# A post-norm attention and feed-forward layer: its loop over token groups written out in full

## The chip, the cores and the metric

The kernel runs on one core of a Trainium2 chip. The metric is the device time of one execution in microseconds (us). The core has five instruction queues that run side by side and meet only at semaphores: TensorE (PE; its weight loads are shown as PEld), VectorE (DVE), ScalarE (ACT), GpSimd (POOL) and SyncE (SP), which here issues every data transfer.

## The reference

The input is 4 sequences of 1024 tokens of width 512, so 4096 tokens. Attention has 16 heads of width 32, one shared key and value head, a rotary embedding on half of each head and a causal window of 128 tokens. The feed-forward part has an inner width of 1536 and weights rounded to fp8.

```python
q, k, v = x @ Wq, x @ Wk, x @ Wv            # rope on q and k
attn = softmax(q @ k.T * scale + window_mask)
x = layernorm(x + (attn @ v) @ Wo + bo)
gate = silu((x @ fp8(gate_w)) * gate_scale)
up = (x @ fp8(up_w)) * up_scale
x = layernorm(x + ((gate * up) @ fp8(down_w)) * down_scale)
```

## The kernel before

The tokens are worked on in groups of 256 (`T`), two tiles of 128, so there are 16 groups (`GROUPS`). A group goes through some hundred named steps. On PE these are: XT turns the input, KV and Q are projections, KT and QT turn the keys and queries, S.a.r makes the scores of four heads of tile a, PT turns probabilities, PV and WO make and project the attention output, X1T turns the normalised rows, G.i and U.i make block i of gate and up, DN.i adds block i to the down projection. The other engines have their own steps with like names; XB on POOL (line 996) adds the bias of a new group to its input, PM on DVE (line 867) masks probabilities. On SP, LD loads a group (lines 454 and 455), ST stores one (line 499).

The order of steps on each engine is written out by hand. `FIRST` holds the steps of the start, where groups 0, 1 and part of 2 are worked on and the weights are rounded. `ORDER` holds one pass: it contains every step of a group once, spread over three ages. Pass n runs the steps of age 0 for group n, of age 1 for group n - 1 and of age 2 for group n - 2 (`AGES` = 3). So in a steady pass each engine does the work of one whole group. A pass on PE begins at G.5 of the oldest group and ends with S.1.0 of the newest.

Line 409 holds a hardware loop (`eng.Fori`), one on each engine, that carries passes 4 to 15 as 6 iterations of two passes (`PAIRS` = 6, `BEFORE` = 4). Pass 3 ahead of it and passes 16 and 17 behind it, where only older groups are left, are written out (`peeled`). Two passes stand in one iteration because several buffers alternate with the parity of the group.

Each step gets its group as a pair `(reg, off)`. In written-out code `reg` is None and the semaphore value in `wait` (lines 296 and 298) and the place of a transfer are constants. In the loop `reg` is the register that counts iterations, and both are worked out from it:

```python
if reg is not None:
    assert at > 0
    eng.wait_ge(sem, reg * (2 * per) + at)
elif at > 0:
    eng.wait_ge(sem, at)
```

Of the kernel before, what the change touches and what calls it, by code (L numbers as in the profile page):

```python
# [36 lines left out]
D = 512  # L37
# [7 lines left out]
T = TILES * P  # L45
# [98 lines left out]
RAMP = 3  # L144
# [34 lines left out]
def steps_of(text):  # L179

    steps = []
    for word in text.split():
        name, at = word.split(":")
        name, *args = name.split(".")
        steps.append((int(at), (name, *map(int, args))))
    return steps


def order_of(engine):

    return steps_of(ORDER[engine])
# [3 lines left out]
AGES = 1 + max(age for engine in ORDER for age, _ in order_of(engine))  # L195


def layer_kernel(nc, x, wq, wk, wv, wo, bo, gate_w, up_w, down_w, gate_s, up_s, down_s, rows, ident_d, seen_d, out):
    TOKENS = x.shape[0]
    GROUPS = TOKENS // T  # L200

    BEFORE = AGES + 1
    PAIRS = (GROUPS - BEFORE) // 2
    assert TOKENS % T == 0 and PAIRS > 0 and x.shape[1] == D

    with ExitStack() as ctx:
        def sb(name, shape, dt=F32):
# [188 lines left out]
        def run(eng, name, step):  # L396

            order = order_of(name)

            def peeled(n):  # L400
                for age, s in order:
                    if 0 <= n - age < GROUPS:
                        step(s, (None, n - age))

            for group, s in steps_of(FIRST[name]):
                step(s, (None, group))
            for n in range(RAMP, BEFORE):
                peeled(n)
            with eng.Fori(0, PAIRS) as j:
                for n in (BEFORE, BEFORE + 1):  # L410
                    for age, s in order:
                        step(s, (j, n - age))
            for n in range(BEFORE + 2 * PAIRS, GROUPS + AGES - 1):
                peeled(n)

        def chunk_src(k):
# [19 lines left out]
        def _(sp):  # L436
# [57 lines left out]
            def store_y(g):  # L494
# [4 lines left out]
                sp.dma_start(out_t[:, bass.ds(first, TILES), :], x1[:, off % 2, :, :]).then_inc(y_out[off % 2][0], 16)  # L499

            run(sp, "sync", step)
            sp.wait_ge(y_out[0][0], 16 * ((GROUPS + 1) // 2))
            sp.wait_ge(y_out[1][0], 16 * (GROUPS // 2))

        @block.tensor
        def _(pe):
# [159 lines left out]
            pe.wait_ge(scale_gu_in[0], 16 * 2)  # L666
            nc.tensor.transpose(gu[:, 0, 0, 0:2 * IC], scale_in, ident[0:2 * IC, 0:2 * IC]).then_inc(scales_t[0], 1)
            run(pe, "tensor", step)

        @block.scalar  # L670
        def _(act):
# [96 lines left out]
            step(("SW", 1), (None, 0))  # L768
            act.wait_ge(zeroed[0], 1)
            run(act, "scalar", step)  # L770

        @block.vector
# [328 lines left out]
```

## Time and profile before

| | |
|---|---|
| time, median of 3 runs | 1155.62 us (1153.6 to 1157.07) |
| the profiled execution's own time | 1145.59 us |
| its span, first to last instruction | 1143.8 us |
| PE busy | 1052.3 us, 92% of the span |
| DVE busy | 874.6 us, 76% |
| ACT busy | 718.4 us, 63% |
| POOL busy | 583.0 us, 51% |
| granted TensorE clock, mean | 0.969 of full |

Busy time is the time in which an engine has an instruction in work; the engines overlap, so these don't add up to the span. Register, branch and semaphore instructions belong to an engine's sequencer and are not counted as busy. An engine that sits idle for "issue" waited for nothing that the profile can show.

### The profile page before, as it was taken

What the parts mean: (1) busy time and instruction counts of PE and PEld (TensorE: products, weight loads), DVE (VectorE), ACT (ScalarE), POOL (GpSimd) and SP (SyncE); (2) the same over time, 40 slices, a digit from 0 to 9 for tenths busy, and PEclk for the clock granted to TensorE, in tenths of its full rate; (3) what the DMA queues carried; (4) which work ended last, traced back from release to release, by engine and by line L of the source; (5) the groups of instructions that cost most, each with busy time, mean ns of one, the idle gap of its engine ahead of it and who ended that gap; (6) DMA issues with size and microseconds to landing.
All of it is one profiled execution on the core that took longest, in us unless ns stands there. A gap on an engine that the chain in (4) does not pass through costs nothing.

```text
span 1143.8 us, 23733 instructions
## 1 busy us (share of the span) xinstructions
PE 1052.3 (92%) x7969; PEld 852.7 (75%) x7969; DVE 874.6 (76%) x1665; ACT 718.4 (63%) x2029; POOL 583.0 (51%) x738
## 2 busy tenths in 40 slices
PE   3456898999999989998999999999999999999996
PEld 3344676787888778887778778888778878887875
DVE  5788898869787777868778776978778776877864
ACT  3776785656666755756566565666667566666622
POOL 4877785626444363635336363644537354444632
PEclk9587999999999999999999999999999999999999
DMA  5412200100001010100001010000101010010000
GB/s 177 123 56 76 66 1 1 40 1 20 22 1 40 1 42 1 40 1 21 22 1 40 1 42 2 19 22 2 42 1 40 1 42 1 1 40 1 20 20 19
DMA packets 30529, 31.78 MB, mean 28 GB/s; under 512 B 6680, under 2 KB 19376, under 8 KB 30384
## 3 DMA queue, kind: packets, MB, share of 16 engines
q1 hardware_dynamic: 30384, 29.98, 8.2%
q8 instruction: 74, 1.21, 0.4%
q14 instruction: 71, 0.58, 0.2%
HBM read 21.59 MB, written 8.39 MB: 26 GB/s over the span
## 4 chain that ended last, share of the span: by engine, by line
PE 38%; issue 30%; POOL 18%; DVE 9%; DMA 2%; ACT 2%; POOLq 1%; SPq 0%; DVEq 0%; ACTq 0%
POOL prob L1030 6%; PE gu L647 6%; PE gu L648 6%; PE down L661 5%; POOL hid_lo L1039 5%; PE turned L614 4%; PE pair L582 3%; POOL q_part L1024 2%; DMA out<-x 2%; POOL rstd L966 2%; PE pair L570 2%; POOL rstd L968 2%; PE turned L510 2%; PE turned L512 2%; PE turned L511 2%
## 5 line engine op out<-in xcount | busy, mean ns | idle before, releaser
L1039 POOL TENSOR_TENSOR hid_lo<-mlp_tmp,hid_hi 128x256 fp32r<-128x256 f32 x192 | 142.7, 746 | 249.9 <-ACT hid_hi L765 249.5
L1030 POOL TENSOR_TENSOR prob<-prob,recip 128x512 f32<-128x512 f32 x128 | 142.6, 1119 | 156.4 <-DVE recip L855 156.1
L732 ACT ACTIVATE prob<-prob,top 128x128 f32<-128x128 f32 x512 | 198.0, 390 | 21.8 <-DVE top L850 21.8
L647 PE MATMUL gu<-x1t_hi,gate_q 128*128 128x256 f16 x768 | 179.7, 274 | 19.1 <-issue 13.2
L647 PE MATMUL gu<-x1t_hi,up_q 128*128 128x256 f16 x768 | 180.4, 275 | 0.0
L648 PE MATMUL gu<-x1t_lo,up_q 128*128 128x256 f16 x768 | 180.2, 275 | 0.0
L648 PE MATMUL gu<-x1t_lo,gate_q 128*128 128x256 f16 x768 | 178.8, 273 | 0.0
L661 PE MATMUL down<-down_q,hid_hi 128*128 128x512 f32 x384 | 164.2, 428 | 1.0 <-POOL hid_lo L1039 1.0
L661 PE MATMUL down<-down_q,hid_lo 128*128 128x512 f32 x384 | 152.7, 398 | 0.0
L847 DVE COPY_PREDICATED prob<-seen_q,pair 128x512 f32<-128x512 uint8 x128 | 94.1, 735 | 68.8 <-ACT prob L726 67.2
L759 ACT ACTIVATE mlp_tmp<-gu,half_g 128x256 f32<-128x256 f32 x192 | 89.8, 468 | 86.6 <-PE gu L648 73.3
L726 ACT ACTIVATE prob<-pair,pos 128x512 f32<-128x512 f32 x128 | 87.6, 685 | 57.0 <-PE pair L582 55.1
L1024 POOL TENSOR_TENSOR q_part<-q_part 128x1024 f32<-128x1024 f32 x32 | 76.1, 2377 | 85.9 <-ACT q_part L706 85.9
L867 DVE TENSOR_TENSOR ptc<-pt,seen_h 128x1024 f16<-128x1024 f16 x128 | 106.6, 835 | 16.9 <-issue 15.1
L739 ACT ACTIVATE pt<-turned 128x512 f16<-128x512 f32 x128 | 75.6, 590 | 63.8 <-PE turned L595 63.6
L765 ACT ACTIVATE hid_hi<-mlp_tmp 128x256 fp32r<-128x256 f32 x192 | 79.0, 413 | 58.2 <-DVE mlp_tmp L915 50.7
L647 PEld LDWEIGHTS gu<-x1t_hi,gate_q 128*128 128x128 bf16 x768 | 75.1, 98 | 41.7 <-issue 22.1
L582 PE MATMUL pair<-k_stack,q_stack 128*128 128x256 f32 x512 | 91.5, 302 | 11.9 <-DVE prob L847 10.4
L582 PEld LDWEIGHTS pair<-k_stack,q_stack 128*128 128x128 f32 x512 | 73.6, 194 | 34.0 <-DVE prob L847 22.6
L909 DVE SCALAR_TENSOR_TENSOR mlp_tmp<-mlp_tmp,gu 128x256 f32<-128x256 f32 x192 | 78.5, 409 | 24.5 <-ACT mlp_tmp L759 24.4
L860 DVE SCALAR_TENSOR_TENSOR pt<-turned,pt 128x512 f16<-128x512 f32 x128 | 87.6, 684 | 12.6 <-ACT pt L739 12.6
L732 ACT ACTIVATION_READ_ACCUMULATOR prob<-prob,top 128x1 f32 x512 | 97.1, 190 | 0.0
(110 smaller groups left out, 2473.0 us busy)
## 6 DMA issues: line engine op xcount, KB each, us to landing
xin<-in_L_attn_x SPq DMA_DIRECT2D x16, 512.0 KB, 3.2
out<-x SPq DMA_DIRECT2D x16, 512.0 KB, 2.8
stage<-in_L_ffn_gate_w SPq DMA_DIRECT2D x12, 256.0 KB, 3.1
stage<-in_L_ffn_up_w SPq DMA_DIRECT2D x12, 256.0 KB, 3.4
stage<-in_L_ffn_down_w SPq DMA_DIRECT2D x12, 256.0 KB, 2.6
prob<-in_L_attn_Wq SPq DMA_DIRECT2D x1, 1024.0 KB, 7.9
prob<-in_L_attn_Wo SPq DMA_DIRECT2D x4, 256.0 KB, 6.2
pos<-const_rows SPq DMA_DIRECT2D x16, 49.0 KB, 2.9
```

What stands on the lines that cost most here:

```text
L582: last = nc.tensor.matmul(pair[:, n // 2, (n % 2) * 2 * P:(n % 2 + 1) * 2 * P], q_stack[:, HQ * r + n, :], keys, start=True, stop=True)
L647: nc.tensor.matmul(gu[:, i % 2, u, :], w[:, i, c, :], x1t_hi[:, c, :], start=(c == 0), stop=False)
L648: last = nc.tensor.matmul(gu[:, i % 2, u, :], w[:, i, c, :], x1t_lo[:, c, :], start=False, stop=(c == DC - 1))
L661: last = nc.tensor.matmul(down[:, a, :], part[:, i % HID, a * P:(a + 1) * P], down_q[:, i, :], start=(i == 0 and n == 0), stop=(i == IC - ...
L726: nc.scalar.activation(prob_of[a][:, HQ * r:HQ * r + HQ, :], scores[:, :, 0, :], ACT.Identity, bias=pos[:, par, a, ROW - 1:ROW]).then_inc( ...
L732: last = nc.scalar.activation(prob_of[a][:, h, :], prob_of[a][:, h, :], ACT.Exp, bias=top[:, h:h + 1], accum_out=total_of[a][:, h:h + 1])
L759: nc.scalar.activation(tanh_t[:, i % 2, :], gu[:, i % 2, 0, :], ACT.Tanh, scale=half_g[:, i:i + 1]).then_inc(tanh_done[0], 1)
L847: nc.vector.copy_predicated(p4, seen_q[:].unsqueeze(1).broadcast_to([P, HQ, P]), scores[:, :, 1, :]).then_inc(s_merged[0], 1)
L867: nc.vector.tensor_tensor(ptc[:, r, :, :, :].rearrange("p u h n -> p (u h) n"), pt[:, r, :, :, :].rearrange("p u h n -> p (u h) n"), seen_ ...
L1024: nc.gpsimd.tensor_tensor(q_part_lo, q_rot.unsqueeze(2).broadcast_to([P, H, 2, HD]), q_part_hi, ALU.subtract).then_inc(q_split[0], 1)
L1030: nc.gpsimd.tensor_tensor(p4, p4, recip_of[a][:, HQ * r:HQ * r + HQ].unsqueeze(2) .broadcast_to([P, HQ, P]), ALU.mult).then_inc(normalised ...
L1039: nc.gpsimd.tensor_tensor(hid_lo[:, i % HID, :], hid_t[:, i % 2, :], hid_hi[:, i % HID, :].bitcast(F32), ALU.subtract).then_inc(hid_split[ ...
```

## The change

The loop is gone. Passes 3 to 17 are all written out by the same `peeled`, on all five engines. The order of the steps, the buffers and the arithmetic stay. `FIRST`, `ORDER`, `wait` and every step function are the same text; only the case in which `reg` is a register is never met any more.

```diff
-    BEFORE = AGES + 1
-    PAIRS = (GROUPS - BEFORE) // 2
-    assert TOKENS % T == 0 and PAIRS > 0 and x.shape[1] == D
+    assert TOKENS % T == 0 and GROUPS >= AGES and x.shape[1] == D
...
             for group, s in steps_of(FIRST[name]):
                 step(s, (None, group))
-            for n in range(RAMP, BEFORE):
-                peeled(n)
-            with eng.Fori(0, PAIRS) as j:
-                for n in (BEFORE, BEFORE + 1):
-                    for age, s in order:
-                        step(s, (j, n - age))
-            for n in range(BEFORE + 2 * PAIRS, GROUPS + AGES - 1):
+            for n in range(RAMP, GROUPS + AGES - 1):
                 peeled(n)
```

The program grows by this: PE's listing goes from 2051 rows to 5318 (alike neighbours share a row), ACT's from 559 to 1161.

PE, before, at the end of the loop's two passes: the last PT and S of the pass, the loop's register step and its branch, and behind it G.5 of the first pass after the loop.

```order
L296 REGISTER_ALU
L582 MATMUL pair<-k_stack,q_stack 128x256 x4
L409 REGISTER_ALU
L409 COMPARE_AND_BRANCH
L647 MATMUL gu<-x1t_hi,gate_q 128x256
L648 MATMUL gu<-x1t_lo,gate_q 128x256
```

PE, changed, at the same place (the end of pass 5; line numbers are 8 lower in the changed kernel):

```order
L587 MATMUL turned<-ident,prob 128x128 x4
L574 MATMUL pair<-k_stack,q_stack 128x256 x4
L639 MATMUL gu<-x1t_hi,gate_q 128x256
L640 MATMUL gu<-x1t_lo,gate_q 128x256
```

The register step and the branch are gone, and G.5 of the next pass stands directly behind the scores. The matrix instructions are the same.

ACT, before, where the loop begins (pass 4); ISA rows are register instructions too, and the names in brackets are the semaphores waited for:

```order
L726 ACTIVATE prob1<-pair,pos 128x512 [waits pt_full,s_full]
L765 ACTIVATE hid_hi<-mlp_tmp 128x256 [waits down_done,hid_done]
L409 UNCONDITIONAL_BRANCH
L409 ISA
L296 REGISTER_ALU [waits gu_full]
L759 ACTIVATE mlp_tmp<-gu,half_g 128x256 [waits silu_done]
L296 REGISTER_ALU
L296 REGISTER_ALU [waits gu_full]
L759 ACTIVATE mlp_tmp<-gu,half_g 128x256 [waits silu_done]
```

ACT, changed, at the same place:

```order
L718 ACTIVATE prob1<-pair,pos 128x512 [waits pt_full,s_full]
L757 ACTIVATE hid_hi<-mlp_tmp 128x256 [waits down_done,hid_done]
L751 ACTIVATE mlp_tmp<-gu,half_g 128x256 [waits silu_done,gu_full] x2
L718 ACTIVATE prob1<-pair,pos 128x512 [waits pt_full,s_full]
L724 ACTIVATE prob1,total1<-prob1,top 128x128 [waits max_done]
```

Each wait of the loop has a register instruction ahead of it that works out its value; in the changed kernel the waits stand on the work instructions themselves, for the same semaphores and in the same order. DVE, POOL, PE and SP change in the same way.

## Rows read from the trace of the kernel before

**Rows 1.** The page: busy time of each engine, and granted TensorE clock in 40 slices.

```profile
PE 1052.3 (92%) x7969; PEld 852.7 (75%) x7969; DVE 874.6 (76%) x1665; ACT 718.4 (63%) x2029; POOL 583.0 (51%) x738
...
PEclk9587999999999999999999999999999999999999
```

**Rows 2.** Busy time by stretch, from one group's first XT on PE to another's; columns named in the row.

```profile
core 0: us, PE busy (x) PEld busy (x) DVE busy (x) ACT busy (x) POOL busy (x), PEclk, DMA share, GB/s
229.60:293.50 63.90, 63.63 (x500) 52.26 (x499) 49.96 (x100) 41.64 (x123) 31.19 (x41) 1.00 0.05 19
357.40:425.90 68.50, 65.44 (x500) 53.04 (x499) 52.01 (x100) 41.76 (x123) 31.14 (x41) 0.98 0.06 19
489.80:558.40 68.60, 65.28 (x500) 52.98 (x499) 52.02 (x100) 41.77 (x123) 31.15 (x41) 0.98 0.05 18
622.30:688.60 66.30, 63.80 (x500) 52.16 (x499) 49.89 (x100) 41.77 (x123) 31.29 (x41) 1.00 0.06 19
752.50:818.80 66.30, 63.62 (x500) 52.18 (x499) 49.88 (x100) 41.75 (x123) 31.29 (x41) 1.00 0.06 19
882.70:950.40 67.70, 65.22 (x500) 53.40 (x499) 49.90 (x100) 41.78 (x123) 31.26 (x41) 0.97 0.06 19
950.40:1014.30 63.90, 63.61 (x499) 52.18 (x498) 50.01 (x100) 41.70 (x123) 31.19 (x41) 1.00 0.05 18
229.60:1014.30 784.70, 768.68 (x5977) 629.02 (x5976) 603.80 (x1189) 500.79 (x1465) 374.43 (x492) 0.99 0.06 19
```

**Rows 3.** Line 409, the loop's branches: engine, count, shortest/median/longest in ns, first and last start.

```profile
L409 PEldq COMPARE_BRANCH  x6: 79/3365/3784, 406.6 to 1063.5; - x6
L409 DVEq COMPARE_BRANCH  x6: 55/63/63, 407.9 to 1064.8; - x6
L409 ACTq COMPARE_BRANCH  x6: 40/45/45, 407.9 to 1064.9; - x6
L409 POOLq COMPARE_BRANCH  x6: 40/45/45, 411.6 to 1067.7; - x6
```

**Rows 4.** Timeline of PE: the first G.5 matmul behind the 2nd and 6th branch; idle in brackets.

```profile
542.99 0.28 PE L647 MATMUL gu<-x1t_hi,gate_q 128*128 128x256 f16 x1 [2.95 <-issue]
...
1064.83 0.28 PE L647 MATMUL gu<-x1t_hi,gate_q 128*128 128x256 f16 x1 [0.30 <-DVE mlp_tmp L915]
```

**Rows 5.** Waits of the whole span that ended with no releaser: total, times, longest.

```profile
DVE ptc L867 <- issue: 15.1, 5, 3.1
...
PE gu L647 <- issue: 13.2, 5, 3.0
...
ACT mlp_tmp L759 <- issue: 13.0, 5, 2.7
```

**Rows 6.** Busy time by stretch, behind the 2nd and the 3rd jump (columns as in rows 2).

```profile
544.00:548.00 4.00, 3.63 (x16) 2.45 (x14) 3.97 (x3) 0.76 (x2) 3.40 (x2) 0.57 0.03 10
676.50:680.50 4.00, 4.00 (x52) 2.31 (x50) 3.63 (x7) 2.43 (x10) 3.51 (x2) 1.00 0.01 4
```

**Rows 7.** The same view: the part of pass 3 behind XT, and of pass 4.

```profile
229.60:279.00 49.40, 49.40 (x378) 41.10 (x377) 38.27 (x79) 31.19 (x88) 21.14 (x25) 1.00 0.00 1
293.50:342.90 49.40, 49.40 (x378) 41.00 (x377) 38.34 (x79) 31.22 (x88) 21.09 (x25) 1.00 0.01 1
```

**Rows 8.** The same view: from PV in pass 15 to PV in pass 16.

```profile
1004.20:1068.10 63.90, 63.60 (x503) 52.25 (x505) 49.90 (x100) 41.71 (x122) 31.18 (x42) 1.00 0.05 19
```

**Rows 9.** Line 296, register instructions that work out the values of waits.

```profile
L296 DVEq ALU_OP  x360: 40/40/52, 280.7 to 1062.0; - x180
L296 ACTq ALU_OP  x354: 35/35/38, 280.2 to 1061.5; - x177
L296 PEldq ALU_OP  x312: 32/32/42, 280.2 to 1062.2; - x156
```

**Rows 10.** Transfer queue of PE's instructions: packets, MB, share; whole span, 293.5:357.4, 406:414.

```profile
q8 instruction: 74, 1.21, 0.4%
...
q8 instruction: 3, 0.05, 0.3%
...
q8 instruction: 2, 0.03, 1.8%
```

## The prediction, made before the changed kernel ran

> **What bounds the kernel now.** I read the page first. It puts PE far ahead of the others, 92% of the span against 76% for DVE, and the granted clock is at its full level nearly throughout behind the start [rows 1]. Shares over a whole span hide what a change in one place is worth, so next I cut the span at the first XT matmul on PE of each group. Between two such starts lies exactly one group's work: the same 500 matmuls each time, give or take one record. The reader is to see that there are only two kinds of stretch [rows 2]. Seven of the twelve from 229.6 to 1014.3 us take 63.9 us (two of them are shown), and PE is busy for 63.6 of it: there PE is the bound, with 0.3 us to spare. The other five are all shown; they take 68.5, 68.6, 66.3, 66.3 and 67.7 us for the same instructions. They come at every second group, from 357.4 us on.
>
> Then the loop's own line. Of six branches on PE the longest took 3784 ns and the median one 3365, while the shortest, 79 ns, is the last one, at 1063.5 us, which doesn't jump back [rows 3]. The first of the five that do is at 406.6 us, and a loop of two passes puts one into every second stretch from there on: into the long ones. On the timeline the matmul behind such a branch finds PE idle for 2.95 us with no releaser, and behind the last branch for 0.30 us, for VectorE [rows 4]. All five together are 13.2 us on PE; DVE and ACT show such a wait at the first instruction of the pass too, five times each, although their branches take 63 ns at most [rows 3, 5]. So at each jump back PE, DVE and ACT stand without instructions for about 3 us. PE, the bound, was running nearly without a gap until then, so it can't catch up: its stop goes into the time.
>
> **The change part by part.**
>
> *The five jumps.* Direct from the stretches: 784.7 us for twelve groups, of which 12 x 63.9 = 766.8 would be needed without a jump. The excess is 17.9 us (4.6 + 4.7 + 2.4 + 2.4 + 3.8) [rows 2]. It comes apart as follows. The idle PE time is 13.2 us, less 0.3 us a jump that is there without one as well, so 13.2 - 1.5 = 11.7 us [rows 4, 5]. The rest, 6.2 us, is what comes later: behind the 2nd jump the granted clock was 0.57 over 4 us, the mean of stretches at 2.4 and at 1.2 GHz, while behind the 3rd it stayed at 1.00 [rows 6]. At 0.57 some 4 x 0.43 = 1.7 us of matmul time are lost, and the three long stretches whose mean clock is under 1.00 are just those of 68.5, 68.6 and 67.7 us: 3 x 1.7 = 5.1 us. The last 1.1 us I leave unexplained. Without the jump neither part has a cause: -17.9 us.
>
> *Register instructions and waits.* PE loses 312 of them at 32 ns, ACT 354 at 35, DVE 360 at 40 [rows 9], which is 10.0, 12.4 and 14.4 us of sequencer time. I cost them at nothing. Pass 3 is written out already and pass 4 is in the loop; from XT on, 49.4 us of pass 3 and the same 49.4 us of pass 4 hold 378 matmuls and 49.40 us of busy PE each [rows 7]. So constants gain nothing in place of registers where the matmul queue is full, and that is what hides them; were that cover gone, PE's 10.0 us would be the price. On the other engines they fall into idle time: even DVE has 63.9 - 50.0 = 13.9 us of it in a group, against 360/12 x 40 ns = 1.2 us [rows 2, 9].
>
> *What is late next.* With the stop gone, POOL's XB and DVE's last PM, which meet behind a jump, stand where they stand in a stretch without one, and such stretches show the pitch of 63.9 us twice in a row, from 229.6 us on [rows 2, 7]. Nothing else comes to the top before PE's own 63.6 us.
>
> *Start, passes 3, 16 and 17, and the stores.* Already written out, with the same text: 0.
>
> *The length of the program.* PE's instructions come through a queue of their own, 74 packets of 16 KB over the span and 3 in a group without a jump, where they cost no idle time [rows 2, 10]; it refills while PE works. Right behind a jump there are 2 in 8 us [rows 10], and there it is waited for. Written out, the twelve groups need the same stream as now less the repeated pieces. Bounds for a late packet: nothing, as in the straight stretches, or 2.65 us (2.95 - 0.30), as at a jump. I take nothing, since seven of the twelve stretches are of the first kind.
>
> Sum: 1145.59 - 17.9 = 1127.7 us for the profiled execution. The median of the runs is 10.0 us above that execution, and no row tells where these lie. Taken as the same before and after, the median becomes 1155.62 - 17.9 = **1137.7 us**, 1.5% less. Differences under 0.3%, 3.5 us, can't be told from none here.
>
> A bound for the jumps in other executions: if none of the five meets a lower clock, the excess is 5 x 2.4 = 12.0 us, and if all do, 5 x 4.7 = 23.5 us [rows 2]. That gives 1143.6 and 1132.1 us.
>
> **A rule that speaks against this.** The profile's row has 3365 ns for PE's branch in the median and a longer stretch each time; by the row the sum is the one above [rows 2, 3]. The Trainium skill, "Advanced Engine Details and Errata", section on control flow timing, gives a compare-and-branch about 108 ns; by that alone five of them would be worth some 0.5 us and the time would stay near 1155.1 us, an estimate from that page. On the mechanism the Trainium skill, "Runtime: NRT & Kernel Launch", section on instruction fetch, states that a taken branch to code outside the two pages held forces a fetch before execution goes on; with a branch of 3365 ns beside one of 79 that falls through, the trace agrees.
>
> **The rivals.**
>
> *The jump isn't the cause.* The long stretch comes at every second pass, and buffers alternate with the group's parity too, so a collision of XB with the store before it would fall on the same places; then the branch's own price is that of the one that falls through, 79 ns, five times that is 0.4 us, and the rest stays: 1155.2 us. Against it: pass 3 to 4 and pass 15 to 16 have the parity of the jumps and no jump, and both show 63.9 us [rows 2, 8]. Chance 4%. The 108 ns of the page named above would come to the same.
>
> *Straight code runs out of instructions.* Slower. Long written-out code makes PE's instruction stream fall behind now and then, at a packet's end. The price is 2.65 us each time [rows 4]; from 17.9/2.65 = 7 late packets on there is no gain. Twelve groups at 4 packets are 48; with one in three late, 16 x 2.65 = 42 us are added and the time is 1155.62 - 17.9 + 42.4 = 1180.1 us. For it: that is just what happens at the jumps, and DVE and ACT share a second queue. Against: the straight stretches with 0.3 us of idle PE, and the first 406 us, which are all without a jump [rows 2, 3]. Chance 5%.
>
> *Part of the gain is taken back.* The stops let ACT and POOL catch up, and a longer run without one settles at a longer pitch; or the clock falls elsewhere, at 1.7 us each. With 0.5 us more in each of ten groups 5 us go, with 1.0 us 10 us: 1143 to 1148 us. Against: PE's 63.6 of 63.9 us. Chance 6%.
>
> *The unexplained 10 us of the timed runs sit at the jumps.* A fetch that takes 2 us longer there would make the gain 17.9 + 10.0 = 27.9 us: 1127.7 us. Nothing speaks for it but that the jumps are the one place with a price that varies. Chance 10%.
>
> **How the numbers follow.** The forecast, -12 to -23.5 us, has 75%. The range of 8 in 10 goes from 1129 to 1144 us: the forecast's bounds, 1132.1 and 1143.6 us, and downward most of the way to the fourth rival, since part of the 10 us may be at the jumps. Faster by over 0.3% is the forecast, the fourth rival and most of the third: 90%. Within 0.3%: the first and the rest of the third, 5%. Slower: 5%.
>
> **What would show it.** No branch rows; every stretch from XT to XT between 229.6 us and the last one at 63.9 us with PE busy 63.6; no wait for "issue" of 2.5 us on PE, DVE or ACT; clock 1.00 throughout these stretches; a profiled span near 1125.9 us. Wrong: stretches of 66 us that stay at every second group (first rival), idle PE for "issue" at intervals of some 16 KB of instructions (second), or an even pitch above 64.2 us (third).

## The result and the profile after

The changed kernel took 1128.94 us in the median of 4 runs (1127.58 to 1129.86), against 1154.65 us for the kernel before (4 runs, 1153.60 to 1157.07): ratio 0.9773, 95% interval 0.9753 to 0.9794. That is 25.7 us less, where 17.9 were forecast, and 0.06 us below the range. The direction and the place, the jumps, held. The size of the one term that was counted, what the five jumps cost, did not, and a second cause inside it, DVE's own stop, had no price in the sum. Measured again beside 13 runs of the kernel before it came out at 1129.85 against 1152.71 us, 22.9 us less, ratio 0.9793 (0.9763 to 0.9822).

The page of the changed kernel (1129.86 us, span 1128.1 us), the lines that answer to [rows 1]:

```profile
PE 1051.2 (93%) x7969; PEld 853.4 (76%) x7969; DVE 868.5 (77%) x1665; ACT 718.2 (64%) x2029; POOL 582.9 (52%) x738
...
PEclk9576899999999999999999999999999999999999
```

Busy time by stretch of the changed kernel, cut at the first XT of a group as in [rows 2]: the start, one group out of twelve, all twelve, and the rest.

```profile
0.00:232.30 232.30, 168.97 (x1080) 130.11 (x1081) 183.48 (x304) 156.31 (x393) 158.09 (x173) 0.85 0.23 66
...
551.60:615.50 63.90, 63.64 (x500) 52.29 (x499) 49.93 (x100) 41.73 (x124) 31.18 (x41) 1.00 0.06 19
232.30:998.70 766.40, 763.19 (x5978) 626.97 (x5977) 598.88 (x1189) 500.44 (x1466) 374.20 (x492) 1.00 0.05 19
998.70:1128.10 129.40, 119.07 (x915) 96.33 (x913) 86.16 (x174) 61.45 (x174) 50.62 (x73) 0.98 0.04 13
```

Twelve groups took 766.4 us instead of 784.7 [rows 2], 63.87 us each and all alike, at a granted clock of 1.00. PE is busy for 763.2 of it. The rest, 129.4 us, is what it was (1143.8 - 1014.3 = 129.5). The start, whose instructions the change doesn't touch, took 232.3 us against 229.6. So from one profiled execution to the other the groups gave 18.3 us and the start took 2.7 back.

What ended the idle time of PE at G.i from 225 to 1090 us of the changed kernel, thirteen groups (total, times, longest); it answers to [rows 4, 5]:

```profile
PE gu L639 <- DVE mlp_tmp L907: 3.5, 13, 0.3
```

The stops of 2.5 to 3.0 us "for issue" are gone; what is left is the 0.3 us for VectorE, once a group. The transfer queues that carry instructions, answering to [rows 10] (the second carries those of the other engines; it had 71 packets before):

```profile
q8 instruction: 63, 1.03, 0.4%
q14 instruction: 46, 0.38, 0.1%
```

The written-out program, though longer in memory, fetches less: 63 packets instead of 74 for PE. The experiments below show that the jumps bring the rest: PE's queue carries 74 packets in every kernel with five jumps on PE, 68 with two, 66 with one and 63 with none. So some instructions are fetched again at each jump.

### The profile page after: what moved, and what is told of

Same layout as the page of the kernel before. It is cut to its first block, busy times and chain, and to the rows that moved or that the text cites. A ratio compares the mean times of both kernels' runs of the same rounds, so it can differ in the third digit from the quotient of the medians.

```text
span 1128.1 us, 22260 instructions
## 1 busy us (share of the span) xinstructions
PE 1051.2 (93%) x7969; PEld 853.4 (76%) x7969; DVE 868.5 (77%) x1665; ACT 718.2 (64%) x2029; POOL 582.9 (52%) x738
## 4 chain that ended last, share of the span: by engine, by line
PE 73%; POOL 10%; DVE 10%; issue 3%; ACT 3%; SPq 0%; DMA 0%; POOLq 0%; DVEq 0%; ACTq 0%
PE down L653 13%; PE gu L639 11%; PE gu L640 11%; PE turned L606 6%; PE pair L574 5%; PE turned L587 3%; POOL q_part L1016 3%; PE pair L502 3%; PE pair L504 3%; PE pair L562 3%; PE pair L503 3%; PE turned L502 2%; PE turned L503 2%; PE turned L504 2%; POOL prob L1022 2%
## 5 line engine op out<-in xcount | busy, mean ns | idle before, releaser
L859 DVE TENSOR_TENSOR ptc<-pt,seen_h 128x1024 f16<-128x1024 f16 x128 | 104.3, 817 | 1.9
```

Source lines behind the costliest of these rows:

```text
L859: nc.vector.tensor_tensor(ptc[:, r, :, :, :].rearrange("p u h n -> p (u h) n"), pt[:, r, :, :, :].rearrange("p u h n -> p (u h) n"), seen_ ...
```

## The experiments

All times are medians in us. The kernel before had medians of 1152.71 to 1154.16 in the three comparisons; none of its 50 runs there was faster than 1149.1. Its profiled execution, 1145.59, on which the prediction's sum was built, lies below all of them.

### How much is a jump, and does the rest lie elsewhere?

First the kernel before once more, with no edit, for a second trace.

> The kernel before once more, unchanged: five jumps. The profiled execution of before was 9 to 11 us faster than the other runs of it, the one of the changed kernel lay within its own runs. Theory A (the jumps cost more in most executions than in the profiled one): 1154 to 1156 us, and its trace shows the excess of some 25 us in the five long stretches: 5.1 us each instead of 3.6. Theory B (the jumps cost 17.9 us always and 8 us lie elsewhere): the long stretches again add up to 18 us over 63.9 each, and a stretch elsewhere is longer, the start above all.

1153.91 (10 runs), ratio to before 1.0009 (0.9994 to 1.0025). The stretches of its profiled execution (1153.2 us): the start, the five with a jump, and all twelve.

```profile
0.00:233.10 233.10, 167.88 (x1080) 129.48 (x1081) 184.97 (x304) 156.22 (x393) 158.16 (x173) 0.86 0.23 66
360.90:429.40 68.50, 65.52 (x499) 53.15 (x498) 51.97 (x100) 41.77 (x123) 31.20 (x41) 0.98 0.06 19
493.40:561.80 68.40, 65.16 (x499) 52.82 (x498) 51.91 (x100) 41.68 (x123) 31.20 (x41) 0.98 0.06 18
625.80:695.90 70.10, 65.48 (x499) 52.56 (x498) 52.07 (x100) 41.77 (x123) 31.21 (x41) 0.98 0.06 18
759.90:827.80 67.90, 65.12 (x499) 53.26 (x498) 49.77 (x100) 41.70 (x123) 31.22 (x41) 0.97 0.06 18
891.80:958.00 66.20, 63.70 (x500) 52.15 (x499) 49.87 (x100) 41.76 (x123) 31.24 (x41) 1.00 0.06 19
233.10:1022.00 788.90, 770.82 (x5978) 629.36 (x5977) 606.35 (x1189) 501.20 (x1466) 374.66 (x492) 0.99 0.06 19
```

The twelve groups take 788.9 us, so here the jumps cost 788.9 - 766.4 = 22.5 us, 4.5 each, not 3.6. A single jump costs between 2.3 and 6.2 us. Against the trace of the prediction 4.2 us more lie in the jumps and 3.5 in the start (233.1 instead of 229.6): together the 7.7 us by which this execution's span is longer. So A is right for the larger part, though its 25 us came out as 22.5, and B for the smaller: the first profiled execution met cheaper jumps and a shorter start.

The stretch of 70.1 us shows a second stop of PE. Its timeline, with PE's first instruction behind the jump, then POOL, DVE and PE's next idle time:

```profile
678.55 0.28 PE L647 MATMUL gu<-x1t_hi,gate_q 128*128 128x256 f16 x1 [2.52 <-issue]
...
679.89 2.37 POOL L996 TENSOR_TENSOR x<-xin,bias_o 128x1024 f32<-128x1024 f32 x1 [1.58 <-DMA out<-x]
679.90 2.90 DVE L867 TENSOR_TENSOR ptc<-pt,seen_h 128x1024 f16<-128x1024 f16 x1 [2.99 <-issue]
...
682.72 0.72 DVE L847 COPY_PREDICATED prob<-seen_q,pair 128x512 f32<-128x512 uint8 x1
...
683.49 0.86 PE L582 MATMUL pair<-k_stack,q_stack 128*128 128x256 f32 x4 [2.10 <-DVE prob L847]
```

DVE starts PM.0.3 (line 867) 3 us late and beside XB, takes 2.90 us for it (the median of line 867 is 0.69), and only then masks the scores; PE waits 2.10 us more at S.1.1.

Which of the two steps starts first decides how long the mask step takes. The first and the third jump in the trace of the prediction:

```profile
411.48 2.36 POOL L996 TENSOR_TENSOR x<-xin,bias_o 128x1024 f32<-128x1024 f32 x1 [1.60 <-DMA out<-x]
411.56 2.82 DVE L867 TENSOR_TENSOR ptc<-pt,seen_h 128x1024 f16<-128x1024 f16 x1 [3.09 <-issue]
...
676.38 0.69 DVE L867 TENSOR_TENSOR ptc<-pt,seen_h 128x1024 f16<-128x1024 f16 x1 [2.99 <-issue]
676.38 2.94 POOL L996 TENSOR_TENSOR x<-xin,bias_o 128x1024 f32<-128x1024 f32 x1 [1.60 <-DMA out<-x]
```

Behind five of the ten jumps of the two traces the bias step starts first, by 0.02 to 0.14 us; the mask step then takes 2.76 to 2.90 us, PE waits 0.3 to 2.1 us more at S.1.1, and the stretch takes 68.5 to 70.1 us. Behind the other five the mask step starts first, or within 0.01 us of it; it takes 0.69 us and the bias step 2.84 to 2.94, and the stretches take 66.2 to 68.0 us. Three such long masks are in the second trace and two in the first. The clock fell in all five stretches of the first kind and in two of the second, so not all of the difference is the mask's.

Next, the same twelve passes in fewer, longer iterations: 3 of four passes, then 2 of six. Register waits stay in all of them.

```diff
-    PAIRS = (GROUPS - BEFORE) // 2
+    STRIDE = 4
+    PAIRS = (GROUPS - BEFORE) // STRIDE
...
-                for n in (BEFORE, BEFORE + 1):
+                for n in range(BEFORE, BEFORE + STRIDE):
```

(This is the first of the two; in the second `STRIDE` is 6. The factors of `reg` in the waits and transfers follow.)

> The loop carries the same 12 passes in 3 iterations of 4, so two jumps instead of five; the register waits stay in all 12 passes. Theory A: 1128.9 + 2 x 5.1 = 1139.2 us. Theory B (17.9 us by the jumps, 7.8 us by something that the looped passes have whatever the number of jumps): 1128.9 + 2 x 3.6 + 7.8 = 1143.9 us.

> The same 12 passes in 2 iterations of 6: one jump, all register waits. Theory A: 1128.9 + 5.1 = 1134.1 us. Theory B: 1128.9 + 3.6 + 7.8 = 1140.3 us.

Two jumps: 1140.67 (ratio 0.9879, 0.9848 to 0.9909). One: 1135.35 (0.9838, 0.9811 to 0.9864). Theory A was within 1.5 us both times, B 3.2 and 5.0 us too high. With the row of none and of five:

| jumps | time | over none, per jump | excess of the twelve groups in the trace |
|---|---|---|---|
| 0 | 1128.94 | | 0 |
| 1 | 1135.35 | 6.4 | 771.2 - 766.4 = 4.8 |
| 2 | 1140.67 | 5.9 | 777.6 - 766.4 = 11.2 |
| 5 | 1153.91 | 5.0 | 788.9 - 766.4 = 22.5 |

```profile
231.80:1003.00 771.20, 765.03 (x5978) 627.49 (x5977) 601.06 (x1189) 500.48 (x1466) 374.24 (x492) 1.00 0.06 19
...
231.90:1009.50 777.60, 766.86 (x5977) 627.46 (x5976) 603.15 (x1189) 500.99 (x1466) 374.67 (x492) 1.00 0.06 19
```

The changed kernel has 1128.94 us here, from another set of runs than the other rows; it came out at 1129.85 a second time, so a difference to it is good to about 1 us. The time goes with the number of jumps; twelve passes full of register waits and one jump cost only the jump. In the trace with one jump the looped stretches without it take 63.9 us, as the written-out ones do.

### Whose jump is it?

Each queue has a loop of its own, so it can be kept on some and written out on the others. For the loop on PE alone (in the next four runs only the names in the brackets differ):

```diff
+            if name not in ('tensor',):
+                for n in range(RAMP, GROUPS + AGES - 1):
+                    peeled(n)
+                return
```

> The loop of 6 iterations stays on PE alone; the other four queues are written out. Theory A with PE's own stop as the whole cost (PE is the bound): the same as before, 1154 to 1155 us. Rival (the stops of DVE and ACT at their own jumps add to it, by the late mask step beside the bias step on GpSimd): less, by up to the 6.2 us that the idle time of PE did not explain, so 1147 to 1150 us.

1145.94 (ratio 0.9936, 0.9913 to 0.9959): 17.0 us over the changed kernel, not 25. The rival was right. Two of its stretches with a jump:

```profile
624.40:690.50 66.10, 63.60 (x499) 52.23 (x498) 49.96 (x100) 41.73 (x123) 31.21 (x41) 1.00 0.06 19
492.40:560.50 68.10, 65.15 (x499) 53.30 (x498) 49.86 (x100) 41.71 (x123) 31.17 (x41) 0.97 0.06 18
```

The same stop costs 2.2 us with the clock at its full level and 4.2 us where it fell (66.1 and 68.1 less 63.9). Those are the two prices of PE's own jump.

> PE is written out, the other four queues keep the loop of 6 iterations. PE alone looped gave 1145.9 us, 17.0 over the changed kernel, all looped 1153.8, so 7.9 us more. Theory C (what the others add comes through late instructions of DVE, which matter only on top of PE's own stop or when DVE is late against PE): with PE not stopping DVE is later against it than before, by its own 3 us, so PE waits for the mask step of the scores: 1128.9 + 5 x 1.5 to 5 x 3 = 1136 to 1144 us. Rival D (stops off PE are hidden, since DVE has 14 us of idle time in a group): 1129 to 1131 us.

1158.32 (10 runs from 1146.74 to 1163.76; ratio 1.0039, 1.0014 to 1.0064). Both missed: taking the loop off PE alone makes the kernel no faster, in the median 0.4% slower than before. I had C's mechanism, DVE late against a PE that does not stop, and half its price. The profiled execution is the fastest of the ten, 1146.74 us: PE is held at S.1.1 for 4.4 us behind the one jump where the mask step comes after the bias step, and for 2.1 to 2.6 us behind the others. What the slower executions met has no trace.

> Only DVE keeps the loop. Theory C: nearly the time of the loop on all but PE, 1136 to 1144 us, with long masks (2.5 us or more) behind the jumps and PE waiting for DVE at the scores. Rival D: 1129 to 1131 us.

1158.60 (10 runs; ratio 1.0038, 1.0023 to 1.0053): 15 us above C's range, so this missed too. One queue's jumps alone cost 29.7 us, 5.9 each. The timeline behind its second jump, and whom PE waited for over the whole span:

```profile
548.42 1.79 DVE L871 TENSOR_TENSOR ptc<-pt,seen_h 128x1024 f16<-128x1024 f16 x1 [3.49 <-issue]
550.13 0.72 DVE L851 COPY_PREDICATED prob<-seen_q,pair 128x512 f32<-128x512 uint8 x1
...
550.90 0.74 PE L586 MATMUL pair<-k_stack,q_stack 128*128 128x256 f32 x4 [3.72 <-DVE prob L851]
```

```profile
PE pair L586 <- DVE prob L851: 27.3, 11, 3.7
```

DVE stands still for 3.49 us, and PE, which has no jump, is held for 3.72 us at S.1.1, since the masked scores S.1.0 come late. The mask step takes 1.79 us here, not the expected 2.5 or more: it starts 1.1 us into GpSimd's bias step and ends 0.55 us after it. The clock then falls on top: all five stretches have it, and the two shown take 69.4 and 69.5 us.

```profile
493.90:563.30 69.40, 65.39 (x499) 52.52 (x498) 50.94 (x100) 41.62 (x123) 31.13 (x41) 0.98 0.05 17
627.20:696.70 69.50, 65.52 (x500) 52.57 (x499) 50.99 (x100) 41.71 (x124) 31.14 (x41) 0.98 0.06 17
```

> DVE is written out, the other four keep the loop. Theory C (DVE's stop is what adds to PE's): 1146 us. Rival (ACT's stop of 2.6 us adds as much, or the two share it): 1150 to 1154 us.

1147.24 (ratio 0.9941, 0.9914 to 0.9968): with DVE written out, the others add 1.3 us to PE's own. In the traces PE's five stops for issue sum to 15.1 us here and to 13.3 with the loop on PE alone.

> PE and DVE are written out, ACT, GpSimd and SP keep the loop. Theory E (only the stops of PE and of DVE at the end of a pass reach PE; ACT's and GpSimd's are hidden): 1129 to 1131 us. Rival (ACT's stop of 2.6 us delays the tanh and score copies that PE waits for): 5 x 1 to 5 x 3 us more, 1134 to 1144 us.

1130.72 (ratio 0.9800, 0.9772 to 0.9828). ACT does stop, as its wait shows, and PE's stretch with the jump is 64.1 us:

```profile
ACT mlp_tmp L763 <- issue: 12.9, 5, 2.6
```

```profile
360.20:424.30 64.10, 63.64 (x499) 52.23 (x498) 49.91 (x100) 41.28 (x123) 31.19 (x41) 1.00 0.06 19
```

Its five stretches with a jump take 64.0 to 64.1 us, against 63.87. So a stop as long as PE's is nearly free on ACT; GpSimd shows no wait for issue at its jumps. The jumps on PE and on DVE both reach PE and lie on each other in time: 17.0 and 29.7 us alone, 25 together with the rest. In the kernel before PE's stop hid most of DVE's.

### Does it matter where the loop is cut?

The next two leave the sequence of every engine as it is and move only the place on DVE at which the loop begins and ends. First by two steps:

```diff
+        PM.0.3:2 S.1.0:2
...
-        PM.0.3:1 S.1.0:1 A1.4:2 A2.4:2 S.1.1:1 O3.0:1 A1.5:2 R.1.0:1 A2.5:2 A1.6:2 S.1.2:1 R.1.1:1 A2.6:2 LN1.0:1
+        A1.4:2 A2.4:2 S.1.1:1 O3.0:1 A1.5:2 R.1.0:1 A2.5:2 A1.6:2 S.1.2:1 R.1.1:1 A2.6:2 LN1.0:1
...
+        PM.0.3:0 S.1.0:0
```

(The first line goes to the end of `FIRST`, the last to the end of `ORDER`.)

> All five queues keep the loop; on DVE alone the place of the jump in the sequence is moved by two steps, so that the last mask of the probabilities (PM.0.3) and the mask of the first scores (S.1.0) stand ahead of the jump instead of behind it. The sequence of instructions is the same. Theory C: PM.0.3 no longer starts 3 us late and beside the bias step of GpSimd (2.8 us instead of 1.2), PE does not wait for the scores' mask in addition, and the time is that of PE's own stops, 1146 us. Rival (the additional 7.9 us are PE's clock, or ACT's stop): 1152 to 1155 us.

1148.04 (ratio 0.9947, 0.9929 to 0.9965), 2 us above C's number and 4 below the rival's. The long mask of 2.5 us or more doesn't occur in its trace (PM.0.3 takes 0.7 us; the 1.2 of the expectation is another mask step of the group), nor does the second stop of PE; behind the first jump PE waited for one thing only:

```profile
PE gu L649 <- issue: 2.9, 1, 2.9
```

Then to the place where DVE waits anyway, ahead of S.0.0:

```diff
+            if name == "vector":
+                at = order.index((0, ("S", 0, 0)))
+                head, tail = order[:at], order[at:]
...
+                with eng.Fori(0, PAIRS) as j:
+                    for n in (RAMP, RAMP + 1):
+                        for age, s in tail:
+                            step(s, (j, n - age))
+                        for age, s in head:
+                            step(s, (j, n + 1 - age))
...
```

(What is left out are the steps ahead of and behind the loop, written out.)

> Only DVE keeps the loop, six iterations and five jumps as in the kernel with 1158.6 us, and the same sequence; but the cut lies ahead of S.0.0, where DVE waits 2.99 us for ACT's score copy in every group of the written-out kernel. Theory E, that a jump costs what PE is made to wait: the stop of 3.0 to 3.5 us falls into that idle time, 1129 to 1132 us. Rival (a jump costs some 5.9 us on DVE wherever it stands): 1155 to 1159 us.

1130.69 (ratio 0.9808, 0.9783 to 0.9835): 27.9 us less than the same loop cut 31 us later in the pass (its first jump is at 409.8 us, here at 378.9), and 1.8 above the changed kernel (0.8 above its second measurement). The instruction ahead of which it is cut, in the changed kernel and here behind a jump:

```profile
447.31 0.74 DVE L839 COPY_PREDICATED prob<-seen_q,pair 128x512 f32<-128x512 uint8 x1 [2.99 <-ACT prob L718]
```

```profile
511.07 0.74 DVE L867 COPY_PREDICATED prob<-seen_q,pair 128x512 f32<-128x512 uint8 x1 [3.06 <-ACT prob L746]
```

The stop has disappeared in a wait that was there.

> All five queues keep the loop, PE's cut stays, DVE's lies ahead of S.0.0. Theory E: what is left is PE's own stop, as with the loop on PE alone: 1146 us (1144 to 1148). Rival (two stops at different places of the pass add up): 1154 us or more.

1150.00 (10 runs; ratio 0.9979, 0.9962 to 0.9996), between the two: 4 us above the loop on PE alone. In its trace the first two stretches with a jump are 69.7 and 66.8 us; the first has a mean clock of 0.95:

```profile
360.70:430.40 69.70, 66.63 (x500) 53.96 (x499) 49.85 (x100) 41.69 (x123) 31.22 (x41) 0.95 0.05 18
```

No second stop of PE is in it. In the traces the twelve groups take 787.4 us, against 781.5 with the loop on PE alone. PE is busy 4.7 us longer in them (770.97 against 766.31), with a lower clock in three stretches instead of two, and its five stops for issue sum to 14.4 us instead of 13.3. That is where the time lies; why the clock and PE's stops differ between the two kernels is open.

> The changed kernel once more, beside the kernel before: 1128 to 1130 us, ratio 0.977 to 0.979; every group from the third on 63.9 us apart. Were the first measurement of 25.7 us an accident of its few runs, it would come out at the 17.9 us of the sum: ratio 0.984.

The numbers stand with the result. The gain of 22.9 us is still well over 17.9; at 0.9793 the ratio is a little above the expected 0.977 to 0.979. The 17.9 us of the sum would have been a ratio of 0.984.

## Why the prediction was right and where it failed

*The bound and the 63.9 us: right.* All twelve groups now take what the straight ones took, 766.4 us against the 766.8 of the sum.

*Register instructions at nothing: right*, as far as can be measured. One jump in twelve register passes costs 4.8 us in the trace, about what a single jump does.

*The length of the program at nothing: right.* There is no stop for issue on PE in the twelve groups. The Trainium skill, "Runtime: NRT & Kernel Launch", section "Instruction fetch mechanics", expects straight code to be streamed in sequence and taken branches to break that; the 63 packets against 74 agree. That the stop behind a jump is the wait for such a fetch is likely by this, but no run separates the two. The rival of straight code that starves is refuted, as is the one in which the jump is not the cause. The Trainium skill, "Advanced Engine Details and Errata", section "Control Flow Timing", has 108 ns for a compare-and-branch. That is not what one costs here: the jump back took PE 3.3 to 4.0 us in the runs, and the branch that falls through 79 ns.

*The price of the jumps, 17.9 us: the step that failed.* Two things were wrong in it. I took the excess of one execution for that of all; another trace of the same kernel has 22.5 us, and the medians give 23 to 26. And I wrote that the median's 10.0 us over that execution could be taken as the same before and after. They were not: the changed kernel's profiled execution, 1129.86 us, is the slowest of its four runs, and in the second trace of the kernel before 4.2 of the 7.7 us that its span is longer were in the jumps. 1145.59 was the low end of a quantity that varies, and its two parts were a short start (3.5 us) and cheap jumps (4.2 us). The bound of 4.7 us a jump was too low as well: it came from the same execution, and one stretch of the second trace is 6.2 us over 63.9. Between the two profiled executions, whose difference the 17.9 us were read for, the twelve groups did give 18.3. The fourth rival had the place right in part, at 10%, and that its 1127.7 us is so near is luck; its mechanism, a slower fetch, wasn't it, since PE's branches took 3365 ns in the median in the one trace and 3420 in the other.

*What a jump consists of: partly wrong.* I had PE's idle time, the clock, and 1.1 us left unexplained, and took the stops of DVE and ACT for company. DVE's is a second cause, worth more alone (29.7 us) than PE's (17.0), and hidden by it for the most part. Its signature was in the first trace: behind the first two jumps the mask step took 2.8 us and PE waited 0.5 and 0.4 us at S.1.1, which is most of the 1.1 us left unexplained. The prediction names the meeting of XB and PM and gives it no price. The clock is as I read it: the same stop at 2.2 or 4.2 us.

*Part of the gain taken back: no.* The pitch stays at 63.87 us for twelve groups, and the clock at 1.00.

What stays open: why the granted clock falls behind one stop of 2.5 us and not behind the next, and why it and PE's stops cost 4 us more with all queues looped and DVE cut at its idle place. The start varies between 229.5 and 233.1 us for the same instructions; its granted clock was 0.88 in the two traces with the shortest start (229.5 and 229.6 us) and 0.85 or 0.86 in the others. That was seen, not tested.

## What to carry to other kernels

In this kernel a hardware loop costs what its jump makes the bounding engine wait, not what its instructions cost: look for "issue" waits of some 3 us at the first instructions of the body, on every queue, and ask of each whether the bounding engine comes to wait for it. Either write the loop out, or cut an engine's loop where that engine idles anyway (DVE has such a place of 3 us, PE has none); and don't take the loop off the busiest queue alone. Both together, PE written out and the other queues looped with DVE cut at its idle place, was not tested. Before pricing a term from one execution, compare that execution with the other runs: where it lies outside them, the varying term is the one to bound upward.

## What the runs showed of the hardware

- A jump back stopped PE, DVE and ACT for about 3 us each, whatever the length of the body: PE's branch took 3.3 to 4.0 us for iterations of two passes, about as much for four (3478 and 3584 ns), and 3837 ns for six. On DVE and ACT the branch itself shows 45 to 67 ns and the stop of 2.3 to 3.5 us comes behind it.
- DVE's mask step (two fp16 inputs, 128x1024) and GpSimd's bias step (128x1024, fp32) held each other up, and the one that started first went through. Where the mask step started behind the bias step it ended 0.55 us after it in all 14 cases in the traces, whether it had started 0.02 or 1.2 us after it (so it took 1.69 to 2.90 us, against 0.69 in the median). Where it started first, or within 0.01 us, it kept its 0.69 us and the bias step took 2.81 to 2.94 us instead of 2.38 (8 cases).
- The granted clock fell behind all five of the stops of 3.7 us that DVE's jumps cause, and behind only some of the stops of 2.5 to 3.1 us on PE: 3 of 5 in the first trace, 2 of 5 with the loop on PE alone.
